# The per-batch mix of an AdaLN feed-forward kernel: from one block-diagonal matrix per 128 rows to four row tiles of 32 rows

**Profile.** The page is one execution under the profiler, slowest core; times in us unless marked ns, Lnnn a source line. Parts: engine busy times, 40 slices in busy tenths (PEclk is TensorE's granted clock), DMA queues, the critical chain, the costliest instruction groups (busy, mean ns, idle before and its releaser), DMA issues.

```text
span 251.7 us, 2921 instructions
## 1 busy us (share of the span) xinstructions
PE 240.6 (96%) x1102; PEld 199.9 (79%) x1102; DVE 173.9 (69%) x208; ACT 133.9 (53%) x184; POOL 1.2 (0%) x5
## 2 busy tenths in 40 slices
PE   8989999999974899999999999999999999999994
PEld 8988888887853678888888888888888888888883
DVE  4899789659858358969999998686971635423053
ACT  5299988965995756977547544190242331313000
POOL 1000000000000000000000000000000000000000
PEclk9999999999998999999999999999999999999999
DMA  6999800466796330562472022020031380000044
GB/s 195 408 410 404 295 0 20 152 247 253 255 309 272 102 148 20 233 249 62 189 252 57 30 85 86 0 83 0 19 97 53 104 313 3 0 0 0 0 165 171
DMA packets 12190, 36.11 MB, mean 143 GB/s; under 512 B 1296, under 2 KB 1808, under 8 KB 12176
## 3 DMA queue, kind: packets, MB, share of 16 engines
q1 hardware_dynamic: 12176, 35.92, 40.0%
HBM read 33.82 MB, written 2.10 MB: 143 GB/s over the span
## 4 chain that ended last, share of the span: by engine, by line
PE 73%; ACT 9%; DVE 9%; DMA 5%; issue 3%; SPq 0%; DVEq 0%; ACTq 0%
PE psum L449 12%; PE psum L453 12%; PE psum L451 12%; PE psum L544 10%; PE psum L543 10%; PE psum L545 10%; DMA ring<-in_m 4%; DVE scratch L1071 2%; PE psum L382 2%; PE psum L384 1%; PE psum L383 1%; ACT ring L673 1%; ACT sign L669 1%; ACT y_high L617 1%; PE psum L410 1%
## 5 line engine op out<-in xcount | busy, mean ns | idle before, releaser
L543 PE MATMUL psum<-w_high,y_high 128*128 128x512 f32 x112 | 43.6, 389 | 0.0
L544 PE MATMUL psum<-w_low,y_high 128*128 128x512 f32 x112 | 43.6, 389 | 0.0
L545 PE MATMUL psum<-w_high,y_low 128*128 128x512 f32 x112 | 43.6, 389 | 0.0
L1040 DVE TENSOR_TENSOR y_low<-hidden,y_high 128x1024 fp32r<-128x1024 f32 x14 | 17.0, 1222 | 25.5 <-ACT y_high L739 25.3
L739 ACT CAST y_high<-hidden 128x1024 fp32r<-128x1024 f32 x14 | 14.7, 1054 | 35.0 <-PE psum L545 35.0
L449 PE MATMUL psum<-y_high,w_high 128*128 128x512 f32 x80 | 31.8, 397 | 0.0
L451 PE MATMUL psum<-y_low,w_high 128*128 128x512 f32 x80 | 31.4, 393 | 0.0
L453 PE MATMUL psum<-y_high,w_low 128*128 128x512 f32 x80 | 31.4, 392 | 0.0
L449 PE MATMUL psum<-y_high,plain_w_high 128*128 128x512 f32 x60 | 23.9, 398 | 6.0 <-ACT hidden L703 4.7
L967 DVE SCALAR_TENSOR_TENSOR ring<-sign,coeff,ring 128x1024 f32<-128x1024 fp8e4 x19 | 24.3, 1278 | 1.1 <-ACT sign L656 1.1
L545 PEld LDWEIGHTS psum<-w_high,y_low 128*128 128x128 f32 x112 | 21.0, 188 | 4.4
(11 more groups left out here) (99 smaller groups left out, 400.2 us busy)
## 6 DMA issues: line engine op xcount, KB each, us to landing
ring<-in_m SPq DMA_DIRECT2D x34, 512.0 KB, 4.8
ring<-in_w SPq DMA_DIRECT2D x9, 512.0 KB, 4.5
hidden<-in_w SPq DMA_DIRECT2D x6, 512.0 KB, 13.1
scratch<-in_w SPq DMA_DIRECT2D x5, 512.0 KB, 4.5
hidden<-in_x SPq DMA_DIRECT2D x2, 1024.0 KB, 7.1
scratch<-in_x SPq DMA_DIRECT2D x1, 2048.0 KB, 9.8
out<-scratch SPq DMA_DIRECT2D x8, 256.0 KB, 2.0
hidden<-in_cond_w SPq DMA_DIRECT2D x1, 256.0 KB, 2.7
```

Of the source, the lines that this page charges most:

```text
L543: nc.tensor.matmul(dst, h_high, w_high[:, w_set, m], start=start, stop=False)
L544: nc.tensor.matmul(dst, h_high, w_low[:, w_set, m], start=False, stop=False)
L545: return nc.tensor.matmul(dst, h_low, w_high[:, w_set, m], start=False, stop=stop)
L1040: nc.vector.tensor_tensor(h_part(y_low, u), hidden_of(u).rearrange("p (h t) -> p h t", h=2), h_part(y_high, u).bitcast(F32), ALU.subtract)\
```

**Old kernel.**

| | us |
|---|---|
| median of 3 runs | 253.83 (253.4 to 254.56) |
| the profiled execution, own time | 253.43 |
| its span | 251.7 |
| TensorE (PE) busy | 240.6 (96%) |
| VectorE (DVE) busy | 173.9 (69%) |
| ScalarE (ACT) busy | 133.9 (53%) |

**Task.**

```python
def reference(x, itok, cond_w, w1, m1, w2, m2, w3, m3):
    # x [32, 32, 512], itok [32] in 0..15, cond_w [16, 32, 32]
    y = jnp.einsum('bct,bcd->bdt', x, cond_w[itok])       # the mix, per batch
    def w(w, base):                                       # binary difference weight
        d = w - base
        return base + jnp.mean(jnp.abs(d)) * jnp.sign(d)
    # _L0_ffn_ref, weights [1792, 512] and [512, 1792]
    gate = jnp.einsum('bsh,ih->bsi', y, w(w1, m1))
    up = jnp.einsum('bsh,ih->bsi', y, w(w3, m3))
    return x + jnp.einsum('bsi,hi->bsh', jax.nn.silu(gate) * up, w(w2, m2))
```

**Modification.** The mix is done for each batch by itself: 32 rows of `x` as weights and the chosen 32 x 32 matrix as moving data, at tile position (32 b, 0) of the array. The output of batch b of each group of a half goes to bank `half * 4 + b`, so a bank no longer holds a group but the b-th batches of four groups; the tile positions turn fastest. The diagonal matrix, its zeroing and the copies that placed its blocks are gone, and so are the semaphores between them. The cast, the remainder and the copy to `y_full` read and write the new order with strided views; the copy is done bank by bank; the counts of `y_copied` double. The first cast of a half waits for all four banks of the half. There are 23 dummy matmuls instead of 26, and a temporary region moves by 512 columns.

```diff
@@ -34,7 +34,7 @@
     RELOADS = 3
     FIRST_RELOAD = PAIRS - RELOADS
     H_SLOTS = 4
-    WARM_UP = 26
+    WARM_UP = 23
     assert UNIT == HIDDEN == HALF == 512 and TILES % 2 == 0 and PER_GROUP * C == P
     assert CANDIDATES == 1 << BITS and KT == 4
 
@@ -95,10 +95,8 @@
         x_in = hidden[:, at:at + GROUPS * HIDDEN].rearrange("p (g t) -> p g t", g=GROUPS)
         at += GROUPS * HIDDEN
         abs_of = [hidden[:, at - i * PAIR:at - (i - 1) * PAIR] for i in (1, 2)]
-        mix_diag = hidden[:, at:at + GROUPS * P].rearrange("p (g n) -> p g n", g=GROUPS)
-        at += GROUPS * P
         choices = hidden[:, at:at + CANDIDATES * C].rearrange("p (s d) -> p s d", s=CANDIDATES)
-        T_AT = at
+        T_AT = TILES * (TOKENS - UNIT) - 2 * PAIR
         w1_diff = hidden[:, TILES * (TOKENS - UNIT):]
         assert T_AT + 3 * PAIR <= TILES * (TOKENS - UNIT) + 2 * PAIR
 
@@ -133,7 +131,6 @@
 
         itok_in = sem("itok_in")
         choices_in = sem("choices_in")
-        diag_zeroed = sem("diag_zeroed")
         x_loaded = [sem(f"x_loaded{i}") for i in range(2)]
         w1_in = [sem(f"w1_in{c}") for c in range(CHUNKS)]
         staged_w = [sem(f"staged_w{i}") for i in range(3)]
@@ -144,8 +141,6 @@
         bits_ready = sem("bits_ready")
         left_copied = sem("left_copied")
         mix_chosen = sem("mix_chosen")
-        even_placed = sem("even_placed")
-        odd_placed = sem("odd_placed")
         const_ready = sem("const_ready")
         y_summed = sem("y_summed")
         y_high_ready = sem("y_high_ready")
@@ -216,6 +211,15 @@
             at = q if q < PAIRS else FIRST_RELOAD + (q - PAIRS) % RELOADS
             return ring[:, at * PAIR:(at + 1) * PAIR]
 
+        def mixed(g):
+
+            return psum[:, g, :].rearrange("p (k g n) -> p k g n", k=KT, g=HG)
+
+        def y_of_batches(buf, g):
+            half, b = g // HG, g % HG
+            return buf[:, half * KT:(half + 1) * KT, :]\
+                .rearrange("p k (g b n) -> p k g b n", g=HG, b=PER_GROUP)[:, :, :, b, :]
+
         def sign_of(q):
             return sign[:, q % (2 * PAIRS), :]
 
@@ -339,24 +343,26 @@
                 sp.dma_start(out_dram[:, g, :], result[:, g, :]).then_inc(out_done, 16)
             sp.wait_ge(out_done, 16 * GROUPS)
 
-        @block.gpsimd
-        def _(pool):
-            nc.gpsimd.memset(mix_diag, 0.0).then_inc(diag_zeroed, 1)
-
         @block.tensor
         def _(pe):
             pe.wait_ge(const_ready, 1)
             for _ in range(WARM_UP):
                 nc.tensor.matmul(psum[:, MEAN_BANK, 0:P], mean_of[:], mean_of[:], start=True, stop=True)
-            for g in range(GROUPS):
-                pe.wait_ge(even_placed, (g // HG + 1) * PER_GROUP // 2)
-                pe.wait_ge(odd_placed, (g // HG + 1) * PER_GROUP // 2)
-                pe.wait_ge(x_loaded[g // HG], 16)
+
+            for half in range(2):
+                pe.wait_ge(mix_chosen, (half + 1) * BITS)
+                pe.wait_ge(x_loaded[half], 16)
                 for k in range(KT):
-                    last = nc.tensor.matmul(psum[:, g, k * P:(k + 1) * P],
-                                            x_in[:, g, k * P:(k + 1) * P], mix_diag[:, g, :],
-                                            start=True, stop=True)
-                last.then_inc(y_summed, 1)
+                    for g in range(HG):
+                        for b in range(PER_GROUP):
+                            rows = slice(b * C, (b + 1) * C)
+                            last = nc.tensor.matmul(
+                                psum[:, half * HG + b, k * P + g * C:k * P + (g + 1) * C],
+                                x_in[rows, half * HG + g, k * P:(k + 1) * P],
+                                left[half][rows, 0, g, :], start=True, stop=True,
+                                tile_position=(b * C, 0))
+                            if k == KT - 1 and g == HG - 1:
+                                last.then_inc(y_summed, 1)
 
             def mean(phase, parts):
                 if phase == gate:
@@ -389,7 +395,7 @@
                 pe.wait_ge(early_low_ready, u + 1)
                 for half in range(2):
                     pe.wait_ge(y_low_ready, (half + 1) * HG)
-                    pe.wait_ge(y_copied, 1 if u == 0 else 3)
+                    pe.wait_ge(y_copied, 2 if u == 0 else 6)
                     whole(psum[:, BASE_BANKS[u] + half, :], 0, u * UNIT, half).then_inc(early_base_summed, 1)
 
             def early_sign(u):
@@ -397,7 +403,7 @@
                 s = early_sign_of[u]
                 for half in range(2):
                     if u == 0:
-                        pe.wait_ge(y_copied, 2)
+                        pe.wait_ge(y_copied, 4)
                     else:
                         pe.wait_ge(early_base_read, half + 1)
                         if half == 1:
@@ -480,7 +486,7 @@
                 pe.wait_ge(sums_low_ready, i + 1)
                 if i == 0:
                     pe.wait_ge(t_low_ready, 1)
-                    pe.wait_ge(y_copied, 4)
+                    pe.wait_ge(y_copied, 8)
                 elif i == 1:
                     pe.wait_ge(coeff_ready, 1)
                 else:
@@ -612,19 +618,14 @@
         @block.scalar
         def _(act):
             def y_group(g):
-                act.wait_ge(y_summed, g + 1)
-                half, t = g // HG, slice(g % HG * P, (g % HG + 1) * P)
-                nc.scalar.copy(y_high[:, half * KT:(half + 1) * KT, t],
-                               psum[:, g, :].rearrange("p (k n) -> p k n", k=KT)).then_inc(y_high_ready, 1)
+                act.wait_ge(y_summed, (g // HG + 1) * HG)
+                nc.scalar.copy(y_of_batches(y_high, g), mixed(g)).then_inc(y_high_ready, 1)
 
             def y_copy(g):
 
                 act.wait_ge(y_low_ready, g + 2)
-                half, i = g // HG, g % HG
-                dst = y_full[:, half * KT:(half + 1) * KT, i * P:(i + 2) * P]\
-                    .rearrange("p k (g n) -> p k g n", g=2)
-                src = psum[:, g:g + 2, :].rearrange("p g (k n) -> p k g n", k=KT)
-                nc.scalar.copy(dst, src).then_inc(y_copied, 1)
+                for b in (g, g + 1):
+                    nc.scalar.copy(y_of_batches(y_full, b), mixed(b)).then_inc(y_copied, 1)
 
             def t_high(i, first):
                 act.wait_ge(t_added, i + 1)
@@ -739,13 +740,6 @@
                 nc.scalar.copy(h_part(y_high, u), hidden_of(u).rearrange("p (h t) -> p h t", h=2))\
                   .then_inc(h_high_ready, 1)
 
-            def odd_blocks(half):
-                groups = slice(half * HG, (half + 1) * HG)
-                act.wait_ge(mix_chosen, (half + 1) * BITS)
-                for b in range(1, PER_GROUP, 2):
-                    s = slice(b * C, (b + 1) * C)
-                    nc.scalar.copy(mix_diag[s, groups, s], left[half][s, 0, :, :]).then_inc(odd_placed, 1)
-
             act.wait_ge(const_ready, 1)
             nc.scalar.activation(warm[:], mean_of[:, 0:1], ACT.Silu)
 
@@ -754,9 +748,6 @@
                 n = CANDIDATES // 2
                 nc.scalar.copy(left[half], choices[:, 0:n, :].unsqueeze(2).to_broadcast([P, n, HG, C]))\
                   .then_inc(left_copied, 1)
-            act.wait_ge(diag_zeroed, 1)
-            for half in range(2):
-                odd_blocks(half)
 
             for g in range(HG):
                 y_group(g)
@@ -874,10 +865,7 @@
         def _(dve):
             def y_group(g):
                 dve.wait_ge(y_high_ready, g + 1)
-                half, t = g // HG, slice(g % HG * P, (g % HG + 1) * P)
-                nc.vector.tensor_tensor(y_low[:, half * KT:(half + 1) * KT, t],
-                                        psum[:, g, :].rearrange("p (k n) -> p k n", k=KT),
-                                        y_high[:, half * KT:(half + 1) * KT, t].bitcast(F32),
+                nc.vector.tensor_tensor(y_of_batches(y_low, g), mixed(g), y_of_batches(y_high, g).bitcast(F32),
                                         ALU.subtract).then_inc(y_low_ready, 1)
 
             def early_low(u):
@@ -909,7 +897,7 @@
                 def y(first):
                     return y_full[:, first:first + 2, :]
 
-                dve.wait_ge(y_copied, 4)
+                dve.wait_ge(y_copied, 8)
                 if i == 0:
                     nc.vector.tensor_tensor(t_full(0), y(B11), y(B12), ALU.subtract).then_inc(t_added, 1)
                 elif i == 1:
@@ -1073,16 +1061,9 @@
                         bit[:, i, groups].unsqueeze(1).unsqueeze(3).to_broadcast([P, n, HG, C]),
                         upper).then_inc(mix_chosen, 1)
 
-                dve.wait_ge(mix_chosen, (half + 1) * BITS)
-                for b in range(0, PER_GROUP, 2):
-                    s = slice(b * C, (b + 1) * C)
-                    nc.vector.tensor_copy(mix_diag[s, groups, s], left[half][s, 0, :, :])\
-                      .then_inc(even_placed, 1)
-
             nc.vector.memset(mean_of[:], 1.0 / COUNT).then_inc(const_ready, 1)
```

(1 more changed line is left out.)

**After the run.** The kernel now needs 2.7% more time.

The changed kernel takes 261.02 us (median of 4 runs, 260.19 to 261.77) against 254.19 us for the kernel before in the same runs: ratio 1.0272, 95% interval 1.0227 to 1.0317, so 6.8 us slower. The profiled execution took 260.19 us, span 258.4 us, 6.7 us above the span before, so the two traces can be compared stage by stage. The mean granted TensorE clock is 0.967 of full speed instead of 0.993. Each trace shows one execution; ratios and intervals are of the fast executions alone.

What follows compares the result with a forecast made beforehand. The prediction took the chain of waits through the first feed-forward matmul as the bound: mix end 15.5 + casts 1.1 + copy 1.2 = 17.8 us against 16.82, so 0.9 us more, 254.7 us, range 252.0 to 260.0 us.

Steps and rivals of the forecast that it cites:

- the 7.4 us of the sum: Mix: 256 passes of 32 columns, the same 8,192 moving columns as before, take 7.4 us again, ending at 15.5 us.
- The mix can start at about 8.1 us: Before the mix: placing copies of 0.47 us are removed, so it starts at about 8.1 us instead of 8.80.
- A pass of 32 columns costs a quarter of one of 128, 29 ns, with no overlap and with the weight loads hidden: Mix: 29 ns a pass against 115 ns with 128 columns, if row tiles gain no overlap and weight loads stay hidden.
- A pass at 20 ns is the way to faster, 252.8 us: Mix: tiles really overlap, each half needs 2.6 us, first product at 15.8 us, kernel 252.8 us; chance of faster 0.32.
- The casts and copies of the second half lie behind the mix's end, 2.3 us: Behind the mix: two casts (1.07 us) and the copy in two halves (about 1.2 us) all wait for its end.
- The clock is the other risk, from sparse use of the array: At the start: sparse use of the array may lower the granted clock; no size or chance of its own given.
- Weight loads one after another are the way to slower, 262 us: Mix: 256 serial weight loads take 14.7 us, first product at 25 us, kernel 262 us; chance of slower 0.40.
- A shift of the first product passes to the end nearly in full: First feed-forward matmul, at 16.82 us before: its shift reaches the end nearly in full; TensorE's idle at 70 to 80 us absorbs none.

**Why the prediction was wrong.**

It put the time at 254.7 us, within 252 to 260, and most weight on slower (0.40); the kernel took 261.02 us against 254.19, a loss of 6.8 us. Its sum had the first product of the feed-forward part at 17.8 us, and that came at 21.68 us, 3.9 us later; this is what the mix took beyond the 7.4 us of the sum. (One slip is small: 17.8 less 16.82 is 1.0 us and not 0.9, so the sum gives 254.8 us.)

**The main cause** is that the mix of 32-column passes let TensorE's granted clock fall from 2.4 to 1.2 GHz, 2.8 us after it began. At the full clock a pass came every 28 ns, at half every 53 ns; 256 at 28 ns would have taken 7.1 us (an estimate), and they took 11.34 us. The clock stayed low until 24.5 us, so the first products were slow too. With the same passes, order and waits but 128 moving columns each (which gives up the mix's values), the mix stayed at 2.4 GHz, its passes took 7.7 us, and the kernel took 258.55 us, 2.5 us less in spite of a 1.42 us stop of TensorE in the traced mix. The second cause is the waits: the old kernel with the changed kernel's waits behind the mix alone took 257.54 us against 253.75, 3.4 us more by the ratio. Only 1.6 us of this is seen at the first product; in the traced execution, 2.6 us longer in span, the rest came in at 80 to 86 us, where the clock stayed low for longer behind a wait that both kernels have. So the two causes can't be added up from the timed medians, and the account that follows goes by the traces.

The loss up to the coefficient's use (39.95 us instead of 33.75) adds up from the two traces: mix started earlier −0.79; mix longer, 11.34 instead of 7.38, +3.96; TensorE without work behind it, 2.34 instead of 0.64, +1.70; from the first product to the coefficient, 18.27 instead of 16.93, +1.34; together +6.2 us. The low clock accounts for most of it: the mix's +3.96 and the +1.34 of the first products, which ran at half the clock until 24.5 us. Another 0.5 us came in while the next weights were fetched and prepared (not followed up), and that is the 6.7 us between the spans.

Point by point:

- *The mix can start at about 8.1 us.* Right: 8.01 us.
- *A pass of 32 columns costs a quarter of one of 128, 29 ns, with no overlap and with the weight loads hidden.* The number was right at the full clock (28 ns), its reason wrong. With all 128 rows a pass of 32 columns still took 107 ns, against 115 ns for 128 columns, and the kernel took 299.77 us; with the tiles one after another 96 ns, and 295.28 us. The 28 ns come from four row tiles working at once. The Trainium skill, "TensorE: Matmul & The Clock Gate", section "Measured speedup vs the span model", gives 3.07 times for four tiles of 32 rows with 512 columns. This case agrees in kind: 96 to 28 ns is about 3.5 times.
- *A pass at 20 ns is the way to faster, 252.8 us.* Even at the full clock a pass came every 28 ns, in the mix's first 2.8 us. The same page of the Trainium skill, "TensorE: Matmul & The Clock Gate", section "Wait — 56ns, not 53.3ns?", gives a floor of about 25 ns from one matmul's start to the next. No run here tells that floor from a quarter of the 107 ns.
- *The casts and copies of the second half lie behind the mix's end, 2.3 us.* Right: 2.3 us. In the old kernel with these waits alone the pause was 2.23 us, and the first product came 1.6 us late; the time grew by 3.4 us, and the mean clock of most of its executions was lower (0.978 to 0.980 instead of 0.984 to 0.993).
- *The clock is the other risk, from sparse use of the array.* **This is the step that failed**: it was named, but given no time and left out of the sum, and the range ended at 260 us. In the traces it cost 3.96 us in the mix, 11.34 us instead of 7.38 for what the sum put at 7.4, and 1.34 us in the first products. Its reason was off too. Rows don't decide: full-row passes of 32 columns lost the clock 3 us in, and 32-row tiles with 128 columns kept it. Of the six mixes traced without dummies among their passes (one execution each) it fell in the three of 32 columns and held in the three of 128, and TensorE was busy all along when it fell.
- *Weight loads one after another are the way to slower, 262 us.* The time was near by luck, the mechanism wasn't there: the four tiles overlapped. With the tiles one after another the kernel took 295.28 us.
- *A shift of the first product passes to the end nearly in full.* Right, and more than in full: 4.86 us there, 6.2 at the coefficient, 6.7 at the end.

**What to carry to other kernels.**

Cutting a matmul into passes with fewer moving columns saves next to nothing when every pass loads its own weights: here a quarter of the columns cost 107 ns instead of 115. Row tiles win back about that factor by overlap, but no more, so trading one block-diagonal matmul for four tiles left the array time even at best (7.1 us against 7.38, the first an estimate), and the cheap copies for the diagonal (0.47 us) were worth their price. Look at the granted clock in the stretch, not at the busy share: TensorE was 99% busy when it was halved. And before changing which data share a bank, count what then waits for the last pass: the casts and the copy moved from beside the mix to behind it.

**What the runs showed of the hardware that was not expected.**

- The granted clock fell to 1.2 GHz under uninterrupted narrow float32 matmuls and stayed there as long as they lasted, 48 us in the kernel with full-row passes of 32 columns.
- A wait of TensorE of 4.7 us, at 74 to 80 us in the kernel before and in the old kernel with the new waits, went with a fall of the clock to half in both, 0.6 us after its end in the one and 0.7 us before it in the other. The clock came back 4.0 us after work resumed in the one and 5.7 us after in the other, so a comparison of two traces can hold about a microsecond that neither kernel's change explains.
- A full-array dummy between row-tile passes took 0.21 us a pass in the chain at the full clock, against 0.115 us back to back: going from tiles to the whole array and back seems to break the overlap, though this was not measured by itself.
- Four row tiles moving 128 columns each kept 30 ns a pass, so four times the columns cost next to nothing: 28 ns became 30.
